# Attention and FFN on one core: PV products in pairs of key tiles, a probability buffer per key tile, the batch loop written out

**Profiler page.** How to read it: one execution, slowest core, us unless ns; L and a number is a source line. 1 busy time by engine, 2 the same in 40 slices (tenths; PEclk the granted TensorE clock), 3 DMA queues, 4 the chain that set the end, 5 groups by cost and what they waited for, 6 DMA issues and landing times.

```text
span 1018.0 us, 17370 instructions
## 1 busy us (share of the span) xinstructions
PE 928.5 (91%) x5698; PEld 642.8 (63%) x5698; DVE 708.8 (70%) x1223; ACT 359.4 (35%) x681; POOL 258.9 (25%) x323
## 2 busy tenths in 40 slices
PE   4389979899798999999888899999999999999994
PEld 2244535455354554555467788888888888888883
DVE  7587756666566566765459577778777877778777
ACT  1026646655566556564753011111111111111124
POOL 2046434654246442321223101110111001110000
PEclk9579999999899999999899899999999999999997
DMA  4746766744357432331342001111011101110004
GB/s 171 103 151 163 219 180 199 183 143 132 102 164 175 138 106 74 91 77 44 106 164 74 3 2 61 62 62 61 1 62 62 62 9 52 62 62 1 1 0 166
DMA packets 49700, 95.41 MB, mean 94 GB/s; under 512 B 11424, under 2 KB 25760, under 8 KB 48608
## 3 DMA queue, kind: packets, MB, share of 16 engines
q1 hardware_dynamic: 49632, 94.53, 31.8%
HBM read 66.72 MB, written 14.02 MB: 79 GB/s over the span
## 4 chain that ended last, share of the span: by engine, by line
PE 73%; DVE 8%; issue 6%; POOL 5%; DMA 3%; ACT 3%; SPq 2%; POOLq 0%; ACTq 0%; DVEq 0%
PE PS L967 18%; PE PS L969 17%; PE PS L968 17%; PE PS L1082 6%; PE PS L1054 5%; PE PS L1072 5%; PE PS L1074 2%; PE PS L1056 2%; DVE negM L820 2%; POOL xL L499 1%; DMA Qs<-parts 1%; POOL co L504 1%; ACT Pt L611 1%; SPq L351 1%; POOL rp L487 1%
## 5 line engine op out<-in xcount | busy, mean ns | idle before, releaser
L820 DVE TENSOR_REDUCE negM<-PS 128x1 f32<-128x384 f32 (+3 forms) x352 | 217.3, 637 | 136.4 <-PE PS L1056 134.9
L611 ACT ACTIVATE Pt<-PS 128x512 f32<-128x512 f32 (+1 forms) x352 | 194.2, 561 | 167.3 <-PE PS L1074 131.9
L967 PE MATMUL PS<-XH,WH 128*128 128x512 f32 x448 | 176.1, 393 | 3.8 <-DVE XL L776 3.8
L968 PE MATMUL PS<-XL,WH 128*128 128x512 f32 x448 | 175.3, 391 | 0.0
L969 PE MATMUL PS<-XH,WL 128*128 128x512 f32 x448 | 175.3, 391 | 0.0
L564 ACT ACTIVATE sg<-PS 128x512 f32<-128x512 f32 x56 | 33.6, 601 | 383.0 <-PE PS L969 383.0
L1054 PE MATMUL PS<-Ks,Qs 96*128 96x384 bf16 (+3 forms) x512 | 144.4, 315 | 25.4 <-DMA Qs<-parts 14.8
L1072 PE MATMUL PS<-Qs,Ks 99*128 99x256 bf16 (+3 forms) x512 | 141.1, 309 | 17.9 <-ACT Pt L611 13.3
L726 DVE TENSOR_TENSOR y<-PS,y 128x512 f32<-128x512 f32 x224 | 138.7, 683 | 0.0
L471 POOL TENSOR_TENSOR Wr<-Wr 128x512 f32<-128x512 f32 x42 | 54.5, 1326 | 318.5 <-DMA Wr<-wall 318.5
L1054 PEld LDWEIGHTS PS<-Ks,Qs 96*128 96x128 bf16 x512 | 51.2, 101 | 121.0 <-DVE negM L820 66.9
(11 more groups left out here) (101 smaller groups left out, 1292.5 us busy)
## 6 DMA issues: line engine op xcount, KB each, us to landing
co<-wall SPq DMA_DIRECT2D x42, 512.0 KB, 5.1
Wr<-wall SPq DMA_DIRECT2D x42, 512.0 KB, 4.2
Qs<-parts SPq DMA_DIRECT2D x96, 128.0 KB, 3.8
o_dram<-Oe SPq DMA_DIRECT2D x32, 256.0 KB, 2.4
xraw<-xt SPq DMA_DIRECT2D x16, 256.0 KB, 3.9
Oc<-o_dram SPq DMA_DIRECT2D x16, 256.0 KB
y<-x SPq DMA_DIRECT2D x4, 1024.0 KB, 7.6
Inv<-inv_dram SPq DMA_DIRECT2D x16, 256.0 KB
```

Of the source, the lines that this page charges most:

```text
L611: act.activation(Pt[:, t % 2, h:h + m, P * t:S], PS[:, BANK_P2 + (g[1] * NU + n) % 2, 0:m * w].rearrange("p (m w) -> p m w", m=m), ACT.Exp ...
L820: dve.tensor_reduce(negM[:, g[1] % 2, h:h + m, t], PS[:, BANKS_P1[(g[1] * NU + n) % 3], 0:m * w].rearrange("p (m w) -> p m w", m=m), AX_X, ...
L967: pe.matmul(dst, stH, moH, start=(k == 0), stop=False)
L968: pe.matmul(dst, stH, moL, start=False, stop=False)
```

**Starting point.**

| | us |
|---|---|
| median of 3 runs | 1021.18 |
| lowest, highest | 1018.03, 1021.41 |
| profiled execution, its own time | 1019.75 |
| its span, first to last instruction | 1018.0 |
| TensorE busy | 928.5 |
| VectorE busy | 708.8 |
| ScalarE busy | 359.4 |
| GpSimd busy | 258.9 |
| TensorE's granted clock, mean over the span | 0.959 of full speed |

**Reference program.**

```python
q, k, v = x @ Wq.T, x @ Wk.T, x @ Wv.T          # split into 32, 8 and 8 heads of 16
q, k = rope(q), rope(k)
logits = where(causal, q @ k.T / sqrt(16), -max)
out = softmax(logits) @ v                        # per head, 512 x 512 probabilities
x = layernorm(x + out @ Wo.T)
W1, W2, W3 = (base + mean(|w - base|) * sign(w - base) for each)
x = layernorm(x + (silu(x @ W1.T) * (x @ W3.T)) @ W2.T)
```

**Change tried.** The two PV products of key tiles 0 and 1 now stand together at unit 9 of the step, and those of tiles 2 and 3 together at unit 2 of the next one. `Pt` becomes a list of four tensors, one for each key tile and only as wide as it needs (512, 384, 256 and 128 columns per head), and the first exponential of a key tile waits for the PV product of the same tile one group before. The loop over batches 1 and 2 becomes two copies of its body with b as a number, so that every wait there compares with a constant; `hold` makes its increment only where the value is a register. Six small tensors become one (`few`), and `negR` goes: GpSimd writes the remainder over the maxima.

```diff
@@ hold
     eng.wait_ge(semaphore, value)
-    eng.sem_inc(passed, 1)
+    if not isinstance(value, int):
+        eng.sem_inc(passed, 1)
...
-        csum = top.enter_context(nc.sbuf_tensor("csum", [P, 4], F32))
-        coef = top.enter_context(nc.sbuf_tensor("coef", [P, 4], F32))
+        few = top.enter_context(nc.sbuf_tensor("few", [P, 6, QT], F32))
+        csum, coef, sd, mean, shift, rs = (few[:, n] for n in range(6))
...
-                Pt = sb1("Pt", [P, 2, GH, S], F32)
+                Pt = [sb1(f"Pt{t}", [P, GH, S - P * t], F32) for t in range(QT)]
...
                 run.section(Section(0, False, True, True))
-                with run.eng.Fori(1, B - 1) as b:
+                for b in range(1, B - 1):
                     run.section(Section(b, True, True, True))
...
-                        pool.tensor_tensor(negR[:], m, mp[:, 0], ALU.subtract).then_inc(max_part, 1)
+                        pool.tensor_tensor(m, m, mp[:, 0], ALU.subtract).then_inc(max_part, 1)
...
-                        act.activation(Pt[:, t % 2, h:h + m, P * t:S],
+                        act.activation(Pt[t][:, h:h + m, :],
...
-                        act.wait_ge(pv_done, g[0] * QT + QT + 2)
+                        act.wait_ge(pv_done, g[0] * QT + 2 * QT)
...
-                    for ring in (g_free, exped, pv_done, co_abs, h_out):
+                    for ring in (g_free, exped, co_abs, h_out):
                         dve.sem_inc(ring, 2)
-                    for ring, free in ((p1_free, 3), (o_out, 1), (o_norm, 1), (o_kept, 16), (max_in, 16), (o_split, 4),
+                    for ring, free in ((p1_free, 3), (pv_done, QT), (o_out, 1), (o_norm, 1), (o_kept, 16), (max_in, 16), (o_split, 4),
...
-                    def pv(g, t):
-                        if t == 0:
+                    def pv(g, t0):
+                        if t0 == 0:
                             pe.wait_ge(o_out, g[0] + 1)
-                        pe.wait_ge(exped, g[0] * NU + LAST2[t] + 3)
-                        for h in range(GH):
-                            last = pe.matmul(PS[32 * h:32 * (h + 1), BANK_O, P * t:S], V[:, t, g[1], :],
-                                             Pt[:, t % 2, h, P * t:S], start=(t == 0), stop=(t == QT - 1),
-                                             tile_position=(0, 32 * h))
-                        last.then_inc(pv_done, 1)
+                        pe.wait_ge(exped, g[0] * NU + LAST2[t0 + 1] + 3)
+                        for t in (t0, t0 + 1):
+                            for h in range(GH):
+                                last = pe.matmul(PS[32 * h:32 * (h + 1), BANK_O, P * t:S], V[:, t, g[1], :],
+                                                 Pt[t][:, h, :], start=(t == 0), stop=(t == QT - 1),
+                                                 tile_position=(0, 32 * h))
+                            last.then_inc(pv_done, 1)
...
-                                if n == 0 and g3:
+                                if n == 2 and g3:
                                     pv(g3, 2)
-                                if n == 2 and g3:
-                                    pv(g3, 3)
...
-                                if n == 6 and g2:
+                                if n == 9 and g2:
                                     pv(g2, 0)
-                                if n == 9 and g2:
-                                    pv(g2, 1)
```

More of the change, by code:

```diff
@@ L240, in layer @@
         mv = top.enter_context(nc.sbuf_tensor("mv", [P, QT, 2], F32))
-        sd = top.enter_context(nc.sbuf_tensor("sd", [P, QT], F32))
-        mean = top.enter_context(nc.sbuf_tensor("mean", [P, QT], F32))
-        shift = top.enter_context(nc.sbuf_tensor("shift", [P, QT], F32))
-        rs = top.enter_context(nc.sbuf_tensor("rs", [P, QT], F32))
         BANK_Y = 4
@@ L271, in layer @@
             negM = sb("negM", [P, 2, GH, QT], F32)
-            negR = sb("negR", [P, GH, QT], F32)
             mp_all = sb("mp", [P, P], BF16)
@@ L478, in split_max @@
                         pool.wait_ge(max_part, g[0] * 3 + 1)
-                        pool.tensor_tensor(negR[:], m, mp[:, 0], ALU.subtract).then_inc(max_part, 1)
+                        pool.tensor_tensor(m, m, mp[:, 0], ALU.subtract).then_inc(max_part, 1)
                         hold(pool, max_part, g[0] * 3 + 2, passed)
-                        pool.tensor_copy(mp[:, 1], negR[:]).then_inc(max_part, 1)
+                        pool.tensor_copy(mp[:, 1], m).then_inc(max_part, 1)
                         pool.wait_ge(max_part, g[0] * 3 + 3)
-                        pool.tensor_tensor(mp[:, 2], negR[:], mp[:, 1], ALU.subtract).then_inc(max_split, 1)
+                        pool.tensor_tensor(mp[:, 2], m, mp[:, 1], ALU.subtract).then_inc(max_split, 1)
                     def rope_add(r, n):
```

**Forecast.** TensorE was taken to set attention's step time, with some waits on other engines and DMA. Gains of 5.4 (pairing), 0.5 (maxima) and 5.7 (loop) less 1.7 (clock) gave 9.9 us: 1011 us forecast, range 1003 to 1017.5.

**After the run.** The edit saved 1.4% of the run time.

| | before | changed |
|---|---|---|
| median, us | 1020.24 (4 runs) | 1005.95 (4 runs) |
| lowest, highest | 1018.03, 1021.41 | 1004.46, 1007.03 |
| profiled execution, own time | 1019.75 | 1004.46 |
| its span | 1018.0 | 1002.7 |
| mean granted clock | 0.959 | 0.964 |

The ratio is 0.9861, 95% interval 0.9839 to 0.9884: 14.3 us less by the medians (11.8 to 16.4 by the interval), where the sum had 9.9. The time lies inside the range, and the gain is about half as large again as forecast. The parts of the sum are off in both directions. Two executions of the study, one of the kernel before beside e1 to e4 (1321.2 us) and one of e3 (1171.69 us), ran slow at a mean granted clock of 0.65 and 0.74: the ratios leave them out, and the medians move by 0.1 and 0.3 us without them.

The account below looks back on a forecast made before the run.

Parts of the forecast that it names:

- The loop: Boundary between batches 1 and 2: written-out code saves 4.0 us of TensorE's jump and 1.7 of lowered clock, 5.7 together.
- The merges: 32 head groups, two PV merges each: every merge saves 0.18 us of TensorE's mode changes, 11.7 us gross.
- The cover: Places where moved PV products no longer fill TensorE's waiting time: losses of 6.3 us, leaving 5.4 net.
- in an ordinary step this fits: Units 7 to 9: slack of 1.38 us less 1.09 leaves 0.29, handoff needs 0.05, so nothing is late.
- Ends and starts of batches: Three ends lose their merges, 1.1 us; three following starts lose the third PV product's cover, 2.0 us.
- Step 4: Batch 1, unit 9: TensorE waits 1.0 us for exponential 7, queued behind a copy of O that waits for GpSimd.
- Step 3: Batches 1 and 2: TensorE arrives sooner at exponential 4 and waits longer, 2 x 0.36 = 0.7 us lost.
- The clock: New waits of some 1 us bring one more fall to the lower clock, costing 1.7 us; bounds 0 and 3 falls.
- Full value: Rival: ScalarE catches up in every place and no new clock fall, gain 17.4 us, time 1004; chance 0.12.
- Cover lost everywhere: Rival: ordinary steps' 0.29 us margin isn't enough, PV grouping gives nothing, 1017 us or 1016 without the fall; chance 0.15.
- The jump isn't what costs: Rival: written-out code stops at about the same place as the loop's jump, gain 4.2 us, time 1017; chance 0.08.
- slower: Rival: small waits make the clock fall in many steps, 1.7 us each; 1030 us at twelve falls; chance 0.04.

Follow-up runs that it names:

- e1: The kernel before with the loop over batches 1 and 2 written out and no increments behind waits on constants; 1009.24 us, ratio 0.9902.
- e4: The changed kernel with batch 1 in a loop that runs once and batch 2 straight behind it; 1005.86 us, ratio 0.9876.
- e3: The changed kernel with its four buffers and written-out loop, but all PV products back at their old places; 1010.35 us, ratio 0.9911.
- e5: The changed kernel with the semaphore increment put back behind every such wait; 1010.53 us, ratio 0.9922.
- e9: The kernel before with its loop written out and increments kept behind every wait; 1009.26 us, ratio 0.9916.
- e10: The kernel before with its loop written out and increments only behind waits for a register; 1008.39 us, ratio 0.9912.
- e7: The changed kernel with only tiles 2 and 3 paired, at unit 2; tiles 0 and 1 apart at units 6 and 9; 1009.8 us, ratio 0.9924.
- e6: The changed kernel with the pair of tiles 2 and 3 one unit earlier, behind unit 1 instead of unit 2; 1000.78 us, ratio 0.9828.
- e2: The changed kernel with the loop over batches 1 and 2 kept; 1015.93 us, ratio 0.9976.
- e11: The changed kernel with ScalarE's copy of O moved from unit 6 to unit 7, tiles 2 and 3 still at unit 2; 1002.62 us, ratio 0.9854.
- e8: The changed kernel with the pair of tiles 2 and 3 at unit 1 and ScalarE's copy of O at unit 7; 997.94 us, ratio 0.9807.

**Why the prediction was right, and where its parts were wrong.**

That the time lies in the range is in part luck: the loop was worth more than forecast, the pairing less, and the two errors partly cancel.

**The loop, 5.7 predicted, 9 to 10 measured.** Four comparisons: 9.2, 9.1 and 10.0 on the kernel before, 10.0 on the changed one. The step that was right is the boundary: 4.0 us of jump and 1.7 of clock; with the loop written out steps 1.7 + 2.0 got 5.9 us shorter. The step that was short is that nothing else of the loop has a price ("Register instructions in TensorE's queue don't count"), and that one trace's 3.93 us was taken as the jump's price in every run: in the one other trace that has it, of another kernel, it lasted 6.48 us and the boundary cost 8.0. The Trainium skill names the kind of event (Runtime: NRT & Kernel Launch, section Instruction fetch mechanics), and these runs agree that the taken jump stops the engine and written-out code of the same length doesn't. That a fetch fills the time no run shows. The section has no figure; the rival that rested on the 108 ns of Advanced Engine Details and Errata, section Control Flow Timing, is refuted for this jump, while the 0.08 and 0.09 us of a jump not taken are of its order. Only TensorE's jump is slow: in the trace of before those of VectorE, ScalarE, GpSimd and SyncE in the same loop take 40 to 63 ns, and TensorE's in the FFN's loop 208 at the median.

The rest I hadn't looked for. Steps 3 + 4 of batches 1 and 2 take 32.1, 31.7, 32.1 and 31.9 us in the two traces with the loop, and in seven traces without (the change, e1, e3 to e5, e9, e10) between 29.2 and 31.8, mean 30.5: 1.5 us each, 3.0 for the two. On the kernel before it isn't the increments (e9 against e10). Four values against fourteen that vary by 2.6 us carry no cause; what it is stays open.

**The merges, 11.7 gross predicted, 15 measured.** (64 x 0.18 is 11.5.) The mis-sized term is the way out. I read it in the earlier trace rows as 0.09 us, the last pass (0.44) against the first (0.35). But a first pass carries 0.02 to 0.03 us of the entry: inside a pair the same pass takes 0.32, and a pass of tile 0's product 0.43 against 0.45 as the first. Against those the way out is 0.12 for both products (0.55 - 0.43 and 0.44 - 0.32). So the way back and forth costs 0.09 + 0.02 + 0.12 = 0.23 us and not 0.18. The error was to take a pass that itself stood behind a change of mode as the plain one.

**The cover, 6.3 of losses predicted, some 11.5 measured.** To see it without the loop, I compare the mean of the three traces with written-out loop and PV apart (e1, e9, e10) with that of three with the pairs (the change, e4, e5). The attention and the FFN together differ by 3.5 us, and 15 - 3.5 = 11.5; the FFN, with the same instructions in both, has 1.5 of the 3.5, so this is a rough figure:

| | pairs against PV apart, us |
|---|---|
| 0.5, 0.6, 1.1, 1.2, 1.5, 1.6, 2.1, 2.2, 2.5, 2.6, 3.1, 3.2 | -0.21 to -0.24 each, 3.1: -0.47 |
| 1.7, 2.0, 2.7, 3.0 (ends and starts of batches) | -0.9 together (0.4 of it a fall of the clock in one trace) |
| 3.5, 3.6, 3.7 | -0.7, -0.7, -0.8 |
| 1.3, 1.4, 2.3, 2.4 | +0.6 together |
| 3.3 | +1.5 |
| the rest (batch 0, 1.0, 3.4, the last two) | +1.9, of it +1.2 in 0.4, where the clock falls in e4 and e5 |
| FFN, whose instructions are the same | -1.5 |

By the medians the pairs bring 2.5 us with the loop and 2.4 to 4.2 without it (e10 against the change; e3, leaving out its execution named above, against e4), where the sum had 5.4 + 0.5. The places:
- *Ordinary steps* were to gain 0.36 and gained 0.21 to 0.24 of 0.47 gross. The step of the prediction that failed is "in an ordinary step this fits". I had tested unit 7, and there it does fit: nothing waits. I hadn't tested unit 2 of the next step, from which the pair of tiles 2 and 3 had taken the cover as well (0.66 us at unit 0), apart from starts of batches. There ScalarE's sum (0.62 + 0.19 us) stands ahead of exponential 0 in steps 1 and 2. Nor had I tested the projection behind unit 3, which in steps 2, 5 and 6 waits for VectorE to empty its bank, whatever TensorE saved before. e7 shows the loss to be the whole of that pair's gain. e6 shows that placing makes good for the first kind (step 1) and not for the second (steps 2, 5 and 6 keep their length).
- *Ends and starts of batches.* I had 1.1 + 2.0 us lost there (three ends at 0.36, three starts at 0.66), so that an end gains nothing and a start loses 0.30. The middle ones lose less: 2.7 went from 15.29 to 15.13 and 3.0 from 12.97 to 12.72. The 1.69 us for exponential 8 is gone, and in its place TensorE waits for VectorE ahead of pass 1 of unit 9, which it reaches sooner (end of batch 1 in the change):

```profile
256.82 0.22 PE L1070 MATMUL PS<-idb,mk 128*128 128x128 bf16 x1
258.00 0.39 PE L1050 MATMUL PS<-Ks,Qs 96*128 96x512 bf16 x1 [0.95 <-DVE negM L816]
```

- *Step 4* waits as said in the trace of the change: 1.8 us in batch 1 against 1.0 predicted, 1.39 in batch 2, where none was. It doesn't in all: e4 has no such wait in 1.4 and 0.8 in 2.4.
- *Step 3* was to be 0.36 longer idle; steps 3 and 4 together keep their length within what the traces vary. The chain of the changed kernel suggests why (start, us, what; step 1.2 to 1.4; its longest pieces):

```profile
180.27 3.29 DMA o_dram<-Oe
184.96 6.30 DMA Qs<-parts
193.96 3.87 DMA xraw<-xt
199.03 1.27 POOL xL L495
...
202.94 4.32 issue
207.29 1.28 POOL co L500
```

For 28 us most of what sets the end is transfers and GpSimd, with TensorE waiting at intervals. What TensorE saves while such a chain is the longer one turns into waiting. I had given it a row for one wait (2.40 us) and not for the chain, and had left the 4.7 us that TensorE waits for GpSimd's parts of the maxima out of the list.
- *Step 3 of batch 3* is one of the "two steps of batch 3" that I had at 0.5 us each. It is the largest single loss: 11.3 to 11.6 us in the change, e2, e6 and e11 and 13.0 to 13.4 in e4, e5 and e8, against 10.9 to 11.3 with PV apart. TensorE waits there 0.5 to 1.0 us for exponentials with PV apart and 1.3 to 1.9 with the pair at unit 9. On top comes the clock, below.
- *The wait at 144 us* for the transposed maxima, where I had 0.5 us lost, is 3.08 us in the trace of the change against 4.54. Step 1.0, in which it lies, varies by one to two us between traces of one order of PV products, so that the 0.5 can't be read.
- *Batch 3's last steps* gained 0.7 to 0.8 each, more than their merges. I hadn't looked at them apart. With tiles 2 and 3 alone paired (e7) 3.5 and 3.6 fall from 13.13 to 12.49, so what they gain comes from the later third product. Beyond the 0.23 it is a wait for VectorE ahead of pass 1 of unit 6 that is gone. TensorE there in step 3.5, before and in the change:

```profile
455.50 0.22 PE L1074 MATMUL PS<-idb,mk 128*128 128x128 bf16 x1
456.15 0.34 PE L1054 MATMUL PS<-Ks,Qs 96*128 96x384 bf16 x1 [0.42 <-DVE negM L820]
```

```profile
441.12 0.22 PE L1070 MATMUL PS<-idb,mk 128*128 128x128 bf16 x1
441.22 0.34 PE L1050 MATMUL PS<-Ks,Qs 96*128 96x384 bf16 x1
```

0.65 us from start to start became 0.10. This is "VectorE gets its second maxima sooner", for which the prediction had 0.5 us in all: without the third product between units 0 and 1, VectorE's second maximum of the step follows the first at once, where it stood idle for 0.60 us before (at 452.82). With the pair back ahead of unit 2 (e6) part of the wait returns, and 3.5 and 3.6 are 12.65 us.

**Buffers 0, small tensors 0.** Right: e3 has the time of e1.

**The clock, a fall more for 1.7.** In the trace of the change there is none more. Below full clock, the trace of before shows stretches at 148.9, 196.7, 268.4, 319.6 and 493.7 us between batch 1 and the FFN, together 23.9 us; the one after 144.5, 192.2 and 479.0, together 13.7. The fall behind the jump went with the jump, which the loop's term already had. But in e4, e5 and e8 the clock falls in step 3.3, behind the waits named above. The windows of that step in e4 and in the change (columns of the earlier trace rows):

```profile
414.55:427.51 12.96, 11.45 (x104) 6.11 (x102) 8.40 (x16) 7.74 (x15) 5.63 (x8) 0.87 0.55 113
```

```profile
412.82:424.14 11.32, 10.02 (x105) 5.60 (x103) 8.33 (x16) 7.64 (x15) 5.64 (x8) 1.00 0.50 108
```

That is the new fall that the prediction had. The step is 1.6 us longer in e4 and 2.0 in e5, of which 0.2 and 0.6 are longer waits: some 1.4 us for the fall, near its price of 1.7. It comes in three of the seven traces with the pair at unit 9 and in none of the six with PV of tiles 0 and 1 apart (waits of 1.5 to 1.9 us in that step where it comes, 1.3 to 1.7 where it doesn't). Falls elsewhere differ from trace to trace too, and in sum the three kernels with pairs compared above spend 14 to 17 us between batch 1 and the FFN at the lower level, those with PV apart 14 to 24. So the term holds as a place and a price, not as a sum over the kernel. The clock is also what makes runs of one kernel differ (e5 above), so that one trace each can't give its size.

**The signs to look for.** There are 64 groups of PV products without a gap inside, no jump and no idle "issue" near 264 us, ScalarE's waits for PV products are gone, and the clock is at 1.00 behind the boundary: as said. TensorE's waits for exponentials rose to 15.1 us, not 17, but those for VectorE's maxima took 2.2 more, which I hadn't said. An ordinary step is 0.21 to 0.24 us shorter, not 0.36.

**Which rival came nearest.** "Full value" had 1004, near the measured 1006, but for a reason that isn't so: ScalarE didn't catch up. "Cover lost everywhere" is nearer in kind, since half of an ordinary step's gain went; it gave 1017 because it put the loop at 5.7 and had the loss at units 7 to 9. The errors, a loop worth some 4 us more and a pairing worth 2 to 3.5 less, partly cancel. "The jump isn't what costs" and "slower" are refuted.

**What to carry to other kernels.**

When an instruction block of a saturated engine moves, list every unit whose cover it leaves and compare each with what the feeding engines have queued there; here one place was tested and the losses lay at two others, and moving the block by a single unit was worth 3 to 5 us. Removing one wait helps only where the next one behind it isn't as late, so read the place again after each move. A cost read as the difference of two passes is short when the pass taken as plain carries part of it. A jump back over a long body can stop one engine alone for microseconds, and that is read directly in its branch rows. Where a chain of transfers sets the length of a stretch, savings on the busy engine inside it turn into waiting.

**What the hardware showed beyond what I expected.**

- A loop's taken jump over two batches' worth of work on TensorE lasted 3.93 us in one trace and, in another kernel, 6.48, beside 0.08 to 0.09 not taken and 0.04 to 0.06 on the other four engines.
- Going from 128x128 products to 32-column PV products and back costs 0.23 us beyond the passes themselves: 0.09 before the first pass, 0.02 to 0.03 in it, and 0.12 on the way out, for the product of 512 columns as for that of 384 (0.55 against 0.43, 0.44 against 0.32).
- The granted clock of one step was 1.00 in some and 0.87 in other kernels with nearly the same program (3.3 in the change and in e4, windows above), and the step 1.6 to 2.1 us longer, some 1.4 of it by the clock.
- Steps whose lengths repeat to 0.02 us from trace to trace stand beside steps that differ by 3 us between programs that are nearly the same; in the chain of the changed kernel, transfers of 3 to 6 us stand in steps of the second kind, such as 1.3 above.
